# An expert layer turned over: weights stationary, tokens moving in groups of 64, and Wf inside the tile

## The diff under test

The weights become the stationary operand, and the tokens move. A stationary operand is 128 x 128 of one expert's weights, and a matmul moves a group of 64 token rows, so a tile of 128 rows now holds two groups, each with an expert of its own; an expert's rows are rounded up to 64, and the tiles are 39. W3 and W1 take 48 matmuls of 64 columns each per tile, W2 another 48, and b2 comes by two matmuls of 128 columns. The hidden values come out transposed, so the eight transposes and their copy fall away. Hidden biases are columns now: eight small fp32 matmuls ahead of the first tile bring a column for each group into PSUM, VectorE keeps them, and GpSimd copies those of a tile, where an indirect DMA was. The output is split into fp16 high and low parts and multiplied by Wf in the tile (six matmuls of 256 columns) before it is scattered. The tail reads it back in groups of 3, 5, 5 and 5 tiles, weighs and adds on VectorE alone, and has four output buffers instead of two.

```diff
-    NST = (2 * N + E * (P - 1)) // P
+    GT = 64
+    NG = P // GT
+    NST = ((2 * N + E * (GT - 1)) // GT + NG - 1) // NG
+    NTH = (N + GT - 1) // GT
+    NGT = NST * NG
+    NC = max(P, NGT)
     HEAD = 7
+    TG = [(0, 3), (3, 5), (8, 5), (13, 5)]
...
-        sT = arena[:, 0:2 * HID].bitcast(fp16).rearrange("p (z s m n) -> p z s m n", z=2, s=2, m=MH)
-        biases = [arena[:, o:o + 2 * HID].rearrange("p (w n) -> p w n", w=2)
-                  for o in (2 * HID, 4 * HID, 6 * HID, X0 + 2 * HID)]
+        y16 = arena[:, 0:2 * D].bitcast(fp16).rearrange("p (z s n) -> p z s n", z=2, s=2)
+        biases = [arena[:, 2 * D + 2 * MH * NG * x:2 * D + 2 * MH * NG * (x + 1)].rearrange("p (w m g) -> p w m g", w=2, m=MH) for x in range(4)]
...
+            pool.wait_ge(a_wf, 1)
+            nc.gpsimd.tensor_tensor(wf16[:, 1, :, :], wf[:, :, :], wf16[:, 0, :, :], ALU.subtract).then_inc(c_wf, 1)
...
+            def pick_biases(j):
+                nc.gpsimd.tensor_copy(biases[j % 4], bcol[:, :, :, NG * j:NG * (j + 1)]).then_inc(c_b, 1)
...
-            def keep_sT(t):
-                act.wait_ge(p_T, t.j + 1)
-                at_least(act, p_O, t.j - 1)
-                nc.scalar.copy(sT[:, t.z, :, :, :].rearrange("p s m n -> p (s m n)"), bank(2).bitcast(fp16)).then_inc(a_sT, 1)
-
-            def expert(t):
-                if not is_step(t, NST - 1):
-                    take_x(shifted_step(t, 1))
-                if not is_step(t, 0):
-                    keep_sT(shifted_step(t, -1))
+            def first_of_y(t):
+                act.wait_ge(p_O, t.j + 1)
+                at_least(act, p_Z, t.j - 1)
+                nc.scalar.copy(y16[:, t.z, 0, :], bank(4 + t.z, D)).then_inc(a_yh, 1)
+
+            def keep_z(t):
+                act.wait_ge(p_Z, t.j + 1)
+                at_least(act, s_y[t.z], t.half * 16)
+                nc.scalar.copy(yt[:, t.z, :], bank((2, 7)[t.z], D)).then_inc(a_y, 1)
+
+            def silu(t):
                 act.wait_ge(d_u, t.j + 1)
                 at_least(act, d_sl, t.j - 1)
                 nc.scalar.activation(ss[:, t.z, :], uu, ACT.Silu).then_inc(a_s, 1)
                 act.wait_ge(a_s, t.j + 1)
-                at_least(act, p_T, t.j - 1)
+                at_least(act, p_O, t.j - 1)
                 nc.scalar.copy(sh[:, t.z, :], ss[:, t.z, :]).then_inc(a_sh, 1)
+
+            def expert(t):
+                if not is_step(t, 0, 1):
+                    first_of_y(shifted_step(t, -2))
+                if not is_step(t, 0):
+                    silu(shifted_step(t, -1))
+                if not is_step(t, NST - 1):
+                    take_x(shifted_step(t, 1))
+                if not is_step(t, 0, 1):
+                    keep_z(shifted_step(t, -2))
...
-            def weigh_first(i):
-                act.wait_ge(s_gy[i // 6], 64 if i // 6 == 2 else 32)
-                if i >= NM:
-                    act.wait_ge(p_fT, i - NM + 1)
-                m = tile_rows(i)
-                nc.scalar.activation(mt[0:m, i % NM, :], gy[0][0:m, i, :], ACT.Copy, scale=gate[0:m, 0, i:i + 1]).then_inc(a_m, 1)
-
-            for i in range(NM):
-                weigh_first(i)
-            for i in range(NT):
-                act.wait_ge(p_fT, i + 1)
-                if i >= 2:
-                    act.wait_ge(p_f, i - 1)
-                m = tile_rows(i)
-                nc.scalar.copy(fT[:, i % 2, :, 0:m], bank(i % 2, D).rearrange("p (k n) -> p k n", k=KD)[:, :, 0:m]).then_inc(a_fT, 1)
-                if i + NM < NT:
-                    weigh_first(i + NM)
...
+            gv = iota_f[:, 0:NGT]
+            link(V.tensor_tensor(jge[:, :, :], gv.unsqueeze(2).to_broadcast([P, NGT, E]),
+                                 tend[:, :].unsqueeze(1).to_broadcast([P, NGT, E]), ALU.is_ge))
+            link(V.reduce_sum(tab_f, jge[:, :, :], AX.X))
+            link(V.tensor_scalar(tab_f, tab_f, float(E - 1), None, ALU.min))
+            V.tensor_copy(tab[:, :], tab_f)
+            V.tensor_scalar(oh_f, tab_f, lane[:, 0:1], None, ALU.is_equal)
+            V.tensor_scalar(oh_h, tab_f, lane[:, 0:1], None, ALU.is_equal).then_inc(d_tab, 1)
...
+            dve.wait_ge(p_bc, 1)
+            for c in range(4):
+                last = V.tensor_copy(bcol[:, c // 2, 2 * (c % 2):2 * (c % 2) + 2, :], bank(4 + c, 2 * NGT).rearrange("p (m g) -> p m g", m=2))
+            last.then_inc(d_bc, 1)
...
-            def take_y(t):
-                dve.wait_ge(p_O, t.j + 1)
-                at_least(dve, s_y[t.z], t.half * 16)
-                V.tensor_copy(yt[:, t.z, :], bank(4 + t.z, D)).then_inc(d_y, 1)
+            def rest_of_y(t):
+                dve.wait_ge(a_yh, t.j + 1)
+                V.tensor_tensor(y16[:, t.z, 1, :], bank(4 + t.z, D), y16[:, t.z, 0, :], ALU.subtract).then_inc(d_yl, 1)
+
+            def biased(o, src, w, t):
+                b = biases[t.x][:, w, :, :].rearrange("p m g -> p (m g)").unsqueeze(2).to_broadcast([P, MH * NG, GT])
+                return V.tensor_tensor(o.rearrange("p (c n) -> p c n", n=GT), src.rearrange("p (c n) -> p c n", n=GT), b, ALU.add)
...
-            def finish(i):
-                dve.wait_ge(p_f, i + 1)
-                if i >= 2:
-                    dve.wait_ge(s_out[i % 2], 16 * (i // 2))
+            group = [g for g, (t0, n) in enumerate(TG) for _ in range(n)]
+
+            def weigh_first(i):
+                g = group[i]
+                dve.wait_ge(s_gy[g], 64 if g == len(TG) - 1 else 32)
                 m = tile_rows(i)
-                V.tensor_tensor(ot[0:m, i % 2, :], bank(2 + i % 2, D)[0:m, :], h[0:m, i, :], ALU.add).then_inc(d_o, 1)
+                V.scalar_tensor_tensor(out=mt[0:m, i % NM, :], in0=gy[0][0:m, i, :], scalar=gate[0:m, 0, i:i + 1],
+                                       in1=h[0:m, i, :], op0=ALU.mult, op1=ALU.add).then_inc(d_mt, 1)
 
             def weigh_second(i):
                 m = tile_rows(i)
-                dve.wait_ge(a_m, i + 1)
-                V.scalar_tensor_tensor(out=mt[0:m, i % NM, :], in0=gy[1][0:m, i, :], scalar=gate[0:m, 1, i:i + 1],
-                                       in1=mt[0:m, i % NM, :], op0=ALU.mult, op1=ALU.add).then_inc(d_mt, 1)
-
-            for i in range(3):
+                dve.wait_ge(d_mt, i + 1)
+                if i >= NO:
+                    dve.wait_ge(s_out[i % NO], 16 * (i // NO))
+                V.scalar_tensor_tensor(out=ot[0:m, i % NO, :], in0=gy[1][0:m, i, :], scalar=gate[0:m, 1, i:i + 1],
+                                       in1=mt[0:m, i % NM, :], op0=ALU.mult, op1=ALU.add).then_inc(d_o, 1)
+
+            weigh_first(0)
+            for i in range(NT):
+                if i + 1 < NT:
+                    weigh_first(i + 1)
                 weigh_second(i)
-            for i in range(NT):
-                if i + 3 < NT:
-                    weigh_second(i + 3)
-                finish(i)
...
+            def biases_by_tile():
+                pe.wait_ge(d_tab, 1)
+                pe.wait_ge(s_b13, 16)
+                for w in range(2):
+                    for m in range(MH):
+                        c = HID * w + P * m
+                        last = mm(bank(4 + 2 * w + m // 2)[:, NGT * (m % 2):NGT * (m % 2 + 1)], b13[:, c:c + P], oh_f[0:E, :],
+                                  start=(m % 2 == 0), stop=(m % 2 == 1))
+                last.then_inc(p_bc, 1)
+
             def hidden(o, e, w, z, done):
 
-                for k in range(KD):
-                    c = KD * HID * w + HID * k
-                    for x, s in ((0, 0), (0, 1), (1, 0)):
-                        last = mm(o, xt[:, z, x, k, :], wres[:, s, bass.ds(e, 1), c:c + HID].rearrange("p e n -> p (e n)"),
-                                  start=(k + x + s == 0), stop=(k == KD - 1 and x == 1))
+                for g in range(NG):
+                    for m in range(MH):
+                        to = o[:, GT * (NG * m + g):GT * (NG * m + g + 1)]
+                        for k in range(KD):
+                            c = KD * HID * w + HID * k + P * m
+                            for x, s in TERMS:
+                                last = mm(to, wres[:, s, bass.ds(e[g], 1), c:c + P].rearrange("p e n -> p (e n)"),
+                                          xt[:, z, x, k, GT * g:GT * (g + 1)], start=(g + m + k + x + s == 0),
+                                          stop=(g == NG - 1 and m == MH - 1 and k == KD - 1 and x == 1))
                 last.then_inc(done, 1)
 
-            def transpose_s(t):
+            def expert_out(t, e):
                 pe.wait_ge(d_sl, t.j + 1)
-                at_least(pe, a_sT, t.j)
-                for s, src in enumerate((sh, sl)):
-                    for m in range(MH):
-                        o = P * (MH * s + m)
-                        last = tr(bank(2).bitcast(fp16)[:, o:o + P], src[:, t.z, P * m:P * (m + 1)], identh[:, :])
-                last.then_inc(p_T, 1)
-
-            def expert_out(t, e):
-                pe.wait_ge(a_sT, t.j + 1)
-                at_least(pe, d_y, t.j - 1)
```

(136 more changed lines are left out.)

63 lines of the change are left out of this document (32 added, 31 removed).

## What the kernel has to compute

```python
h = layernorm_patch_embedding(x)                 # 64 image tokens per batch entry
h = concatenate([h, txt])                        # 16 x 141 tokens of 256
h = h + attention(layernorm(h))                  # 16 heads of 16
X = layernorm(h)
gating = softmax(X @ Wg + bg)                    # 8 experts
top_k_indices = argsort(gating)[..., -2:]        # two of them per token
h1 = einsum('bsd,edh->bseh', X, W1) + b1         # 256 -> 512
h3 = einsum('bsd,edh->bseh', X, W3) + b3         # 256 -> 512
expert_outputs = einsum('bseh,eho->bseo', silu(h1 * h3), W2) + b2    # 512 -> 256
mixed = sum(topk_w * take_along_axis(expert_outputs, top_k_indices))
out = h + mixed @ Wf + bf
```

## Where the time went without the edit

| what | value |
|---|---|
| median of 3 runs | 703.03 us (702.38 to 704.82) |
| the profiled execution | 704.99 us, span 703.2 us |
| TensorE matmul busy over the span | 521.7 us (74%) |
| VectorE, ScalarE, GpSimd busy | 430.3, 321.8, 297.2 us |
| 440 to 655 us (the loop over tiles): TensorE, VectorE, ScalarE, GpSimd busy | 199.91, 130.22, 119.07, 140.09 us of 215 |
| granted TensorE clock in 440 to 655 us, in 100 to 360 us, in 655 to 704 us | 1.00, 0.64, 0.86 |
| granted TensorE clock in 246 to 248 us | 0.50 |
| first read of the outputs in the tail issued at | 661.56 us |

### One profiled run, no edit

One profiled execution on the slowest core, in us unless ns is written; L12 is line 12 of the kernel. 1 busy time (PEld: TensorE's weight loads), 2 busy tenths in 40 slices (PEclk: granted clock), 3 DMA queues, 4 the chain that ended last, 5 costly groups with the idle time before them and its releaser, 6 DMA issues.

```text
span 703.2 us, 14519 instructions
## 1 busy us (share of the span) xinstructions
PE 521.7 (74%) x5175; PEld 358.9 (51%) x5176; DVE 430.3 (61%) x924; ACT 321.8 (46%) x604; POOL 297.2 (42%) x316
## 2 busy tenths in 40 slices
PE   1493238963888788888689635999999999999276
PEld 1382113531656565656477622565565655556254
DVE  1777984543776767676547694665565556566144
ACT  2130154531675757575721501655655555555152
POOL 9106100033645454544410505887876665652100
PEclk9997557985565555555568555999999999999879
DMA  9700001589356535721210204545444444441373
GB/s 215 181 1 0 0 0 20 204 171 260 95 120 140 126 101 114 150 65 46 59 31 0 102 33 142 180 146 170 144 161 150 137 158 153 161 151 55 115 216 87
DMA packets 48360, 80.22 MB, mean 114 GB/s; under 512 B 6458, under 2 KB 35252, under 8 KB 47924
## 3 DMA queue, kind: packets, MB, share of 16 engines
q0 software_dynamic: 14352, 46.69, 21.2%
q1 hardware_dynamic: 33504, 32.42, 18.7%
q10 hardware_dynamic: 452, 0.40, 0.3%
HBM read 61.97 MB, written 17.38 MB: 113 GB/s over the span
## 4 chain that ended last, share of the span: by engine, by line
PE 49%; ACT 16%; DVE 15%; DMA 11%; issue 6%; SPq 3%; POOL 0%; POOLq 0%; DVEq 0%; ACTq 0%
PE ps L1512 16%; PE ps L1533 8%; ACT arena L709 4%; DMA out<-arena 3%; DMA qk_scratch<-weights 3%; DMA weights<-in_x 3%; ACT xn L704 3%; PE ps L1522 3%; PE ps L1443 2%; DVE xn L890 2%; PE ps L1223 2%; PE ps L1395 2%; ACT weights L695 2%; PE ps L1271 2%; PE ps L1288 2%
## 5 line engine op out<-in xcount | busy, mean ns | idle before, releaser
L1512 PE MATMUL ps<-weights,shared_c 128*128 x516 | 128.1, 386 | 13.6 <-issue 12.8
L1512 PEld LDWEIGHTS ps<-weights,shared_c 128*128 128x128 f16 x516 | 48.0, 99 | 57.2 <-issue 18.3
L762 ACT COPY arena<-ps 128x1024 f16<-128x1024 f16 x43 | 43.5, 1012 | 50.8 <-PE ps L1522 50.8
L1533 PE MATMUL ps<-weights,arena 128*128 x516 | 64.4, 274 | 0.0
L608 POOL DMA_INDIRECT arena<-in_b,tab x43 | 52.7, 1225 | 21.8 <-DVE shared_c L1149 16.4
L623 POOL DMA_INDIRECT y_scratch<-shared_c,dst_i x43 | 42.4, 987 | 45.6 <-DVE shared_c L1138 42.9
L704 ACT ACTIVATE xn<-ps,shift 128x512 f32<-128x512 f32 x32 | 22.4, 699 | 79.3 <-PE ps L1288 79.0
L596 POOL DMA_INDIRECT shared_c<-x_scratch,src_i x43 | 42.2, 982 | 37.3 <-DVE tab L1121 24.5
L757 ACT COPY shared_c<-ps 128x512 f16<-128x512 f16 x43 | 25.2, 585 | 70.7 <-PE ps L1504 70.7
L953 DVE TENSOR_REDUCE mx<-ps 128x8 f32<-128x1024 f32 x32 | 39.0, 1220 | 30.1 <-PE ps L1288 30.1
L1149 DVE TENSOR_TENSOR shared_c<-ps,arena 128x512 f32<-128x512 f32 x43 | 29.7, 691 | 40.7 <-PE ps L1512 40.7
(11 more groups left out here) (256 smaller groups left out, 1317.4 us busy)
## 6 DMA issues: line engine op xcount, KB each, us to landing
stage<-in_L_ffn_W POOLq DMA_DIRECT2D x24, 256.0 KB, 3.3
weights<-in_L_ffn_W POOLq DMA_DIRECT2D x24, 256.0 KB, 3.2
qk_scratch<-weights SPq DMA_DIRECT2D x8, 564.0 KB
arena<-qk_scratch SPq DMA_DIRECT2D x32, 141.0 KB, 4.5
weights<-in_x SPq DMA_DIRECT2D x3, 1024.0 KB, 15.4
v_scratch<-weights SPq DMA_DIRECT2D x17, 136.0 KB, 3.9
x_scratch<-shared_c SPq DMA_DIRECT2D x3, 768.0 KB, 3.7
arena<-qk_scratch SPq DMA_DIRECT2D x32, 70.5 KB, 4.8
```

Source lines behind the costliest of these rows:

```text
L762: nc.scalar.copy(sT[:, t.z, :, :, :].rearrange("p s m n -> p (s m n)"), bank(2).bitcast(fp16)).then_inc(a_sT, 1)
L1512: last = mm(o, xt[:, z, x, k, :], wres[:, s, bass.ds(e, 1), c:c + HID].rearrange("p e n -> p (e n)"), start=(k + x + s == 0), stop=(k == K ...
L1533: last = mm(o, sT[:, t.z, x, m, :], wres[:, s, bass.ds(e, 1), c:c + D].rearrange("p e n -> p (e n)"), start=False, stop=(m == MH - 1 and x ...
```

## Forecast, written ahead of the run

TensorE was taken to bound the expert stage. From 703 us, the loop gained 0, the tail saved 14 and work ahead of the first tile added 1, giving 690 us, range 674 to 716.

## Timing with the edit

The kernel now needs 54.3% more time.

| what | before | after |
|---|---|---|
| median | 702.7 us, 4 runs (700.64 to 704.82) | 1084.31 us, 4 runs (1083.33 to 1085.32) |
| ratio, with 95% interval | | 1.543 (1.538 to 1.548) |
| span of the profiled execution | 703.2 us | 1083.6 us |
| first hidden matmul starts | 431.7 us | 434.6 us |
| last output matmul of the loop ends | 658.4 us | 1048.0 us |

The kernel became 381 us slower. The loop over tiles went from 226.7 us to 613 us, although it has 39 tiles instead of 43; the tail became 11.5 us shorter.

What follows compares the result with a forecast made beforehand.

Steps and rivals of the forecast that it cites:

- the price of a pair: Expert loop: a weight load and a 64-column matmul take 29 ns, the load hidden, judged from attention's 27 ns.
- The strongest way to the other side: Expert loop: register-addressed instructions can't be fed fast enough, a pair costs 35 ns or more, kernel near 724 us; slower 0.23.
- The pauses between tiles: Expert loop: issue and gaps bring a tile from 5.2 to 5.7 us.
- The array's work: Expert loop: 144 pairs 4.2 us, plus Wf, transposes and b2 bias, 5.2 us a tile before issue and gaps.
- The tail: After the loop: VectorE operations of 15 us for 18 tiles, smaller first read; about 14 us less than 41 us.
- The work ahead of the first tile: Before the expert loop: the wider group table and the bias columns add 1 us.

## Looking back

### Why the prediction was wrong

**The outcome and its main cause.** 690 us were forecast, in a range of 674 to 716; the kernel took 1084 us instead of 703. Almost all of the loss is TensorE's sequencer working out weight addresses: with the expert of each weight slice made a constant, and everything else kept, the changed kernel took 747 us. With the reads of the expert table taken out as well it took 682 us. The spans divide the 380.4 us that the profiled executions differ by: 1083.6 - 745.3 = 338.3 us for the register operations, 745.3 - 680.1 = 65.2 us for the table reads, and 680.1 - 703.2 = -23.1 us for all the rest of the change. The first share isn't the pace of the pairs alone: the pauses ahead of the hidden part were 92.6 us in all with the register operations and 52.1 without, so 40.5 of the 338.3 us are longer pauses. The second share holds the 52.1 us that were left of them.

**The step that failed: the price of a pair.** The prediction took a pair of a weight load and a 64-column matmul at 29 ns, from a burst of 48 pairs in attention that ran at 27 ns a pair. For the array and for plain instructions that was right: with constant addresses a pair takes 29 ns in burst after burst. But the pairs in attention have addresses fixed when the program is built, and those in the expert loop have not. They need two register operations for every three pairs, 96 a tile where the kernel before had 16, and a pair takes 85 to 88 ns in two of a tile's three bursts of 48; in the third, which stands behind the product with Wf, it takes 59. The trace of before had these operations on the lines of the expert products (344 on that of the hidden part, 46 ns each). They cost nothing there, because a matmul of 256 or 512 columns covered them at 111 or 215 ns. The stream read for the price was of the wrong kind.

**Why not simply 46 ns each.** The profile shows a register operation as 46 ns, and two of them for three pairs would have fitted, nearly, behind three matmuls. What one takes from the stream is much more. Kernels with one, two and three for every three pairs took 842, 1084 and 1311 us. At the start of a tile three pairs take 88 ns with nearly none, 128 with one, 263 with two and 385 with three. That fits some 130 ns for each, with the loads and matmuls hidden within that; so the first adds only 40 ns, and each further one the whole. A load with its address in a register, but no operation of its own, costs nothing extra in a burst (with every load of a group reading the same slice, 29 ns a pair, and 759 us for the kernel, against 747 with constant addresses). Why an operation holds the stream for three times the length that the profile gives it, no run shows.

**The strongest way to the other side was named, and far too cheap.** The prediction said that a pair might cost 35 ns or more because instructions with register addresses can't be fed fast enough, and priced that at 724 us with a chance of 0.23 for slower. The direction and the place, TensorE's instruction stream, were right. The mechanism was near, but not the one that happened: instructions with register addresses were fed at two per 29 ns in bursts, and what costs is the operation that works out a new address. The size of the rival was a guess just above the estimate, where a count of the register operations times a bound for each was at hand: even 46 ns each for the 96 a tile, not hidden, would have been 39 x 4.4 = 172 us.

**The pauses between tiles were mis-sized too.** The prediction kept issue and gaps at 0.5 us a tile, after the kernel before, where the issue pause comes once per four tiles, at 1.4 to 1.6 us. With the addresses constant, 1.03 us stood ahead of every tile and 3.00 us ahead of every fourth, and all of it went when the table reads were taken out. With groups of 128 tokens, where a tile has one read instead of two and half the register operations, it was 0.80 us ahead of most tiles. A tile of the changed kernel reads two expert numbers, and it reads them behind its last matmuls; before, eight transposes still stood between the read and the next tile's first matmul, and the queued matmuls were long ones. That the short matmuls leave less queued work to cover a read fits this, but no run separates it from the place and the number of the reads.

**The array's work was right.** Forecast were 5.2 us a tile without issue and gaps, and measured are 5.4 us with constant addresses and the table reads out. The loop then takes 215.1 us from its first hidden matmul to the end of its last W2 product, against 226.7 us before; the forecast had 222 with all pauses in.

**The tail was about right.** Forecast were 14 us less, measured are 11.5: from the first read of the outputs to the end 30.1 us against 41.6. The timeline shows what was missed: VectorE's two operations a tile start 0.40 us apart, near the 0.42 forecast, but it waits 6.28 us for the first store, whose issue stands behind that of all the reads, at 1063.24 us. The first issue of a read (SPq is SyncE's queue of transfers), and the wait of VectorE (DVE):

```profile
1053.54 0.36 SPq L493 DMA_DIRECT2D shared_c<-y_scratch  x1
...
1070.21 0.48 DVE L1210 SCALAR_TENSOR_TENSOR arena<-arena,gate 128x256 f32<-128x256 f32 x1 [6.28 <-DMA out<-arena]
```

**The work ahead of the first tile** was put at 1 us. The first hidden matmul starts 2.9 us later in the changed kernel than before, and 2.6 us earlier with the addresses constant and the reads out, so 1 us can't be told from the differences between executions.

**The lower clock is a consequence.** The loop ran at a granted clock of 0.63 against 1.00 before, but 48 pairs took 4 us at full clock and 46 did at half: the pace is the sequencer's. The Trainium skill, on the page TensorE: Matmul & The Clock Gate, in the section "Wait — 56ns, not 53.3ns?", says that TensorE's sequencer keeps one clock whatever the array does; these 48 and 46 pairs agree with it. With the register operations and the reads gone, the clock of 440 to 640 us is 1.00 again. What the half clock does cost is small beside the rest: the six matmuls by Wf take 1.49 us at half clock and 0.82 at full.

**Two other causes fall.** It isn't the number of instructions: the run with constant addresses and no table reads has the same 9,576 matmuls and as many loads, in 682 us. It isn't their being fetched again: the instruction queue carried 1.74 MB in the changed kernel against 0.56 MB before, but with groups of 128 tokens it carried 0.67 MB and a pair at the start of a tile still took 87 ns. With that size the kernel took 809 us: half the pairs, in two of three bursts at nearly the same price (87 and 82 ns, and 56). Fetching may still have a part in the pause once per four tiles. It was 3.0 us with constant addresses and 3.5 us with one register operation per three pairs, where the queue carried 0.75 and 0.80 MB, and 6.7 to 7.2 us with two and with three, where it carried 1.74 and 1.79 MB. The pause goes with the traffic and not with the count of the operations; that the one makes the other is not shown.

### What to carry to other kernels

Before turning long matmuls into short ones, count what else goes with each in the instruction stream: an address that depends on a register brought two register operations for every three matmuls here, and they are hidden behind matmuls of 215 ns and laid bare behind those of 27. Take the price of a stream from a stream of the same kind, and if there is none, price the step by count and bound; here making the matmul twice as long (groups of 128) took the kernel from 1084 to 809 us, and without the register operations, with the experts fixed, it was 747. If the weights must be picked by a register, let it be the operand of few, long instructions, or arrange the slices so that one address serves several loads: a reused register address cost nothing in a burst here. No kernel that keeps the choice of expert was built that way.

### What the runs showed of the hardware that was not expected

- A register operation that the profile gives as 46 ns set a pace of about 130 ns in TensorE's stream: three pairs of a load and a matmul took 88, 128, 263 and 385 ns with nearly none, one, two and three of them. With two, the pace was the same at either clock (48 pairs in 4 us at 1.00, 46 at 0.50).
- A load of 128 x 128 fp16 weights and a matmul of 64 columns follow each other at 29 ns in bursts of 48 with hardly a break, for 200 us; the array's 64 columns at 2.4 GHz are 26.7 ns of it.
- With two reads a tile of a number from SBUF into TensorE's registers, 1.03 us stood without work ahead of a tile and 3.00 us ahead of every fourth, where the queued work is 29-ns pairs; without the reads both were gone, and the kernel was 65 us shorter.
